# Keeping the split halves of the query/key weights in DRAM instead of splitting them again in each group

## The chip, the cores and the metric

The kernel runs on one core of a Trainium2 chip. The metric is the device time in microseconds of one execution; lower is better. TensorE (PE) multiplies matrices, VectorE (DVE), ScalarE (ACT) and GpSimd (POOL) work elementwise, and SyncE (SP) issues all transfers here.

## What is computed

A decoder layer over x of shape (16, 128, 256) in float32: attention with 16 heads of width 128, then a gated convolution, then a linear layer with binarised weights, each behind a layer norm and added to x.

```python
x = x + attn(layernorm(x), w_qkv, w_o)              # 16 heads of width 128, softmax
x = x + ssm_gate(ctx, ctx, layernorm(x), ssm, D)    # kv products, causal convolution over 256, times q
x = x + layernorm(x) @ binarised(weight).T + bias
```

## The kernel before

**Tiling.** The 16 sequences go in four groups of four (512 tokens). Each engine runs a stream of its own, written out by hand: group 0 ("first"), a hardware loop over groups 1 and 2 ("middle"), group 3 ("last") and a remainder ("after"). Within a group every engine walks the slots t = 0 to 15, one head of attention each. Slot t of TensorE holds the query and key projections of head t (`project_qk`, L827), the output product of head t-3 (`output_product`, L870), the scores of head t-1, the column sums of head t-2 (`column_sums`, L859) and the value projection of head t. The engines meet only through semaphores.

**Split operands.** A float32 product is made of three float32r products (`three`, L807): high half times high half, high times low, low times high. Each operand of these is split into a rounded high half and the remainder. For the query and key weights this is done by GpSimd in `split_head` (L331): w_hi at L339, w_lo at L342, both 128x512, once per head and group, 64 times in all. It reads w_raw, which SyncE fills in `load_head` (L251), two transfers per head. All three tiles hold two heads; head h uses the half h % 2. The value and output weights are split once, in group 0, by ScalarE (`prep_high`, L480, L482) and VectorE (`prep_low`, L674) from tiles that `load_prep` (L261) fills for two heads at a time.

**VectorE's slot.** vals_lo of head t-3 (L613, the output product waits for it), the reciprocal and product for probs of head t-2 (L596), probs_lo (L601, the column sums wait for it), then early pieces of the former group, the row maximum neg_max of head t-1 (L585), the weighing v_sb of head t-2 (L609), then late pieces.

**The gating of the former group** is mixed into slots 5 to 10 by the tables L70 to L74. VectorE takes the products of sequences 0 and 2 (`gate_part`, L224: eight instructions at L231 and seven at L235) and all sums over the products (`mix`, L629), GpSimd the products of sequences 1 and 3.

```python
MIX_EARLY = {5: [("gate", 0, 0), ("gate", 0, 1)], 6: [("mix", 0, 0)], 7: [("mix", 0, 1)], 8: [("gate", 2, 2)],
MIX_LATE = {5: [("gate", 0, 2)], 6: [("mix", 1, 0), ("mix", 1, 1)], 7: [("gate", 2, 0), ("gate", 2, 1)],
GATE_POOL = {6: [(1, 0), (1, 1)], 7: [(1, 2)], 8: [(3, 0)], 9: [(3, 1), (3, 2)]}
```

**SyncE's stream** in a group (L288): for each head h from 2 the weights; in group 0 also the prepared weights at odd h, and at h = 4, 6 and 8 the three steps that build the Toeplitz rows (`toeplitz_part`, L275: a small store, a 2 MB transfer from DRAM to DRAM, a 2 MB load); at h = 5 the next x, at h = 10 the next context, and at the end the next group's heads 0 and 1, x2 and the result y of the former group (`store_y`, L268).

Of the kernel before, what the change touches and what calls it, by code (L numbers as in the profile page):

```python
# [23 lines left out]
F32 = mybir.dt.float32  # L24
# [6 lines left out]
def decoder_layer(nc, x, ctx_in, w_qkv, w_o, ssm, skip, w_lin, bias, out):  # L31
    P = 128
    NSEQ, SEQ, DM = x.shape
    HD = P
    HEADS = w_o.shape[0] // HD
    PAIRS = HEADS // 2
    KC = DM // P
# [52 lines left out]
    with ctx:  # L90
# [6 lines left out]
        def sem(name):  # L97
            return ctx.enter_context(nc.semaphore(name))
# [18 lines left out]
        w_hi = sb("w_hi", [2, 2, KC, HD], FR)  # L117
        w_lo = sb("w_lo", [2, 2, KC, HD], FR)
# [53 lines left out]
        pad_sb = flat1[:, 2 * WB:2 * WB + 3 * P]  # L172
        skip_sb = sb("skip_sb", [1])
        pad_dram = nc.dram_tensor("padded_kernel", [CH, 3 * P], F32, kind="Internal")
        rows_dram = nc.dram_tensor("toeplitz_rows", [P, CH, 2 * P], F32, kind="Internal")

        bank_qk = [bank("bank_q"), bank("bank_k")]
# [5 lines left out]
        x_loaded = [sem("x_loaded0"), sem("x_loaded1")]  # L183
        x2_loaded, ctx_loaded = sem("x2_loaded"), sem("ctx_loaded")
        w_loaded = [sem("w_loaded0"), sem("w_loaded1")]
        prep_loaded = [sem("prep_loaded0"), sem("prep_loaded1")]
        lin_loaded, ssm_loaded = sem("lin_loaded"), sem("ssm_loaded")
        pad_stored, rows_stored, toeplitz_loaded = sem("pad_stored"), sem("rows_stored"), sem("toeplitz_loaded")
# [9 lines left out]
        w_hi_ready, w_ready = sem("w_hi_ready"), sem("w_ready")  # L198
        qk_done = [sem("q_done"), sem("k_done")]
# [19 lines left out]
        def after(eng, signal, count):  # L219

            if not isinstance(count, int) or count > 0:
                eng.wait_ge(signal, count)
# [25 lines left out]

        @block.sync
        def _(sp):  # L250
            def load_head(g, h):  # L251

                after(sp, w_ready, g * HEADS + h - 1)
                for m in range(2):
                    sp.dma_start(w_raw[:, h % 2, m], w_dram[m, :, :, h * HD:(h + 1) * HD]).then_inc(w_loaded[h % 2], 16)

            def load_x(g):
                for s in range(2):
# [28 lines left out]

            def group(kind, g, last):  # L288
                for h in range(2, HEADS):
                    load_head(g, h)  # L290
                    if kind == "first" and h % 2 == 1 and h // 2 + 1 < PAIRS:
                        load_prep(h // 2 + 1)
                    if kind == "first" and h in (4, 6, 8):
                        toeplitz_part(h // 2 - 2)
                    if h == 5 and not last:
                        sp.wait_ge(xT_ready, 2 * g + 2)
                        load_x(g + 1)
                    if h == 10 and not last:
                        sp.wait_ge(x_written, bank_turn(kind, g, ("ctx", 1)))
                        sp.dma_start(ctx_sb[:, :, :], ctx_dram[g + 1]).then_inc(ctx_loaded, 16)  # L300
                if not last:
                    load_head(g + 1, 0)
                    load_head(g + 1, 1)
                if kind != "first":
                    sp.wait_ge(y_biased, 2 * g)
                    sp.wait_ge(ln_ready[2], 2 * g)
                    sp.dma_start(x2[:, :, :], x_dram[g]).then_inc(x2_loaded, 16)
                    store_y(kind, g)

            load_x(0)  # L310
            load_head(0, 0)
            load_head(0, 1)
            load_prep(0)
            load_prep(1)
            sp.dma_start(ctx_sb[:, :, :], ctx_dram[0]).then_inc(ctx_loaded, 16)
# [12 lines left out]

        @block.gpsimd
        def _(pool):  # L330
            def split_head(g, h):  # L331

                r = h % 2
                after(pool, qk_done[1], g * HEADS + h - 1)
                pool.wait_ge(w_loaded[r], g * 16 * HEADS + 32 * (h // 2 + 1))
                raw = w_raw[:, r].rearrange("p m c n -> p (m c n)")
                hi = w_hi[:, r].rearrange("p m c n -> p (m c n)")
                lo = w_lo[:, r].rearrange("p m c n -> p (m c n)")
                nc.gpsimd.tensor_tensor(hi, raw, zero[:, :].to_broadcast([P, 2 * KC * HD]),  # L339
                                        ALU.add).then_inc(w_hi_ready, 1)  # L340
                pool.wait_ge(w_hi_ready, g * HEADS + h + 1)
                nc.gpsimd.tensor_tensor(lo, raw, hi.bitcast(F32), ALU.subtract).then_inc(w_ready, 1)  # L342

            def power(k, n, s):
# [52 lines left out]
            def group(kind, g, last):  # L397

                for t in range(2, HEADS + 2):
                    if kind != "first" and t == 5:  # L400
                        power(1, g - 1, 0)
                        power(1, g - 1, 1)
                    if t < HEADS and kind != "after":
                        split_head(g, t)
                    if t >= HEADS and not last:
                        split_head(g + 1, t - HEADS)
                    if kind != "first":
                        for q, part in GATE_POOL.get(t, ()):
                            gate(kind, g, q, part)
                        if t == 12:  # L410
                            for s in range(2):
                                power(2, g - 1, s)
                                if kind == "after":
                                    add_bias(kind, g, s)
                            if kind != "after":
                                add_bias(kind, g, 0)
                                add_bias(kind, g, 1)
                    if kind != "after":
                        steps = (10, 11, 13, HEADS + 1) if kind == "last" else (10, 11, 13, 14)
                        if t in steps:  # L420
                            products(kind, g, steps.index(t))
                    if t == 14 and not last:
                        power(0, g + 1, 0)
                        power(0, g + 1, 1)

            power(0, 0, 0)
            power(0, 0, 1)
            split_head(0, 0)
            split_head(0, 1)
            group("first", 0, False)  # L430
            with pool.Fori(1, LAST) as g:
                group("middle", g, False)
# [373 lines left out]
        def _(pe):  # L806
# [17 lines left out]
                                                   ln[:, 2 * s + b, c * P:(c + 1) * P], ident[:, :])  # L824
                return last

            def project_qk(g, h, m):  # L827

                if m == 0:
                    pe.wait_ge(w_ready, g * HEADS + h + 1)  # L830
                after(pe, qk_ready[m], g * HEADS + h)
                for c in range(KC):
                    if h == 0 and m == 0:
                        pe.wait_ge(xT_ready, 2 * g + c + 1)
                    last = three(bank_qk[m][:, :], w_hi[:, h % 2, m, c], w_lo[:, h % 2, m, c],
                                 xT_hi[:, c], xT_lo[:, c], c == 0, c == KC - 1)
                last.then_inc(qk_done[m], 1)
# [142 lines left out]
            def group(kind, g, last):  # L980
                for t in range(HEADS):
                    if kind != "after":
                        project_qk(g, t, 0)
                    write_bank(kind, g, (t, 0))
                    if kind != "after":
                        project_qk(g, t, 1)
                    if runs(kind, t - 1) and kind == "after":
                        scores(g, t - 1)
                    write_bank(kind, g, (t, 1))
# [49 lines left out]
```

## Time and profile before

| | us |
|---|---|
| median of 3 runs (621.21 to 622.48) | 622.2 |
| span of the profiled execution | 620.2 |
| TensorE busy | 558.5 (90%) |
| VectorE busy | 432.9 (70%) |
| GpSimd busy | 328.6 (53%) |
| ScalarE busy | 318.8 (51%) |
| moved by DMA | 34.47 MB, 56 GB/s |

The profile is of one execution. Its own time is given by its span, from the first to the last instruction, which stands 2.0 us below the median of the runs. Busy times are shares of the span over stages with different limits, so that a stretch has to be looked at by itself.

### The profile page before, as it was taken

Reading aid. Unit: us, or ns where it says so; the run is one execution under the profiler, and the core shown is the slowest. Engines: PE = TensorE matmul, PEld = TensorE weight load, DVE = VectorE, ACT = ScalarE, POOL = GpSimd, SP = SyncE. Lnnn points to the kernel's source line nnn. Section 1 sums busy time; section 2 is a strip of 40 time slices with the busy share of each in tenths; the row PEclk is TensorE's granted clock in tenths of the full one; section 3 lists DMA queues with packets and bytes.
Section 4 is the critical chain, followed back from the end, with each engine's and each line's share of the span. In section 5 each row is a group of like instructions: output and inputs, shape, how many; then the busy total and the mean of one; then the engine's idle time right before and its main releaser. Section 6 shows DMA issues by size and latency. Waiting matters only on the chain.

```text
span 620.2 us, 10103 instructions
## 1 busy us (share of the span) xinstructions
PE 558.5 (90%) x3272; PEld 490.6 (79%) x3272; DVE 432.9 (70%) x789; ACT 318.8 (51%) x954; POOL 328.6 (53%) x420
## 2 busy tenths in 40 slices
PE   3999999999969799999987799999996889998294
PEld 2788889998858688898877689898886778887194
DVE  5476564665788876666789985666689986645974
ACT  3567665565555456456544465655644356554100
POOL 4433675534475487453466685653456864802841
PEclk9999999999998999999998999999997989999677
DMA  8485321012102010032102100140111100100000
GB/s 261 148 231 186 103 69 34 1 53 69 43 26 60 26 35 20 17 119 61 38 19 67 34 17 18 33 118 21 33 35 34 32 20 18 53 34 1 0 1 34
DMA packets 50501, 34.47 MB, mean 56 GB/s; under 512 B 2816, under 2 KB 50336, under 8 KB 50336
## 3 DMA queue, kind: packets, MB, share of 16 engines
q1 hardware_dynamic: 50464, 34.00, 18.3%
q8 instruction: 20, 0.33, 0.2%
q14 instruction: 17, 0.14, 0.1%
HBM read 31.87 MB, written 4.22 MB: 58 GB/s over the span
## 4 chain that ended last, share of the span: by engine, by line
PE 59%; DVE 28%; ACT 7%; issue 4%; POOL 1%; DMA 0%; DVEq 0%; ACTq 0%
PE bank_s L856 7%; DVE kv_mem L231 5%; PE bank_o L809 4%; DVE kv_mem L235 4%; PE bank_o L811 4%; PE bank_o L810 4%; DVE vals_lo L613 3%; PE bank_v L809 3%; PE bank_v L810 3%; PE bank_q L809 3%; PE bank_v L811 3%; PE bank_q L811 3%; PE bank_q L810 3%; PE bank_k L811 3%; PE bank_k L809 3%
## 5 line engine op out<-in xcount | busy, mean ns | idle before, releaser
L457 ACT ACTIVATE probs<-bank_s,neg_max 128x128 f32<-128x128 f32 x256 | 90.6, 367 | 131.8 <-DVE neg_max L585 131.8
L339 POOL TENSOR_TENSOR w_hi<-w_raw,zero 128x512 fp32r<-128x512 f32 x64 | 73.5, 1148 | 97.2 <-PE bank_k L811 97.2
L809 PE MATMUL bank_o<-wo_hi,vals_hi 128*128 128x256 f32 x256 | 76.8, 300 | 25.1 <-DVE vals_lo L613 25.1
L342 POOL TENSOR_TENSOR w_lo<-w_raw,w_hi 128x512 fp32r<-128x512 f32 x64 | 94.9, 1483 | 5.0
L601 DVE TENSOR_TENSOR probs_lo<-probs,probs_hi 128x512 fp32r<-128x512 f32 x64 | 60.3, 942 | 40.8 <-ACT probs_hi L465 40.4
L364 POOL TENSOR_TENSOR kv_mem<-ctx_T 128x256 f32<-128x256 f32 (+7 forms) x128 | 61.1, 512 | 52.2 <-PE bank_x L930 28.0
L585 DVE TENSOR_REDUCE neg_max<-bank_s 128x4 f32<-128x512 f32 x64 | 44.0, 688 | 55.3 <-PE bank_s L856 55.1
L613 DVE TENSOR_TENSOR vals_lo<-v_sb,vals_hi 128x512 fp32r<-128x512 f32 x64 | 48.9, 764 | 40.7 <-ACT vals_hi L475 40.7
L809 PEld LDWEIGHTS bank_o<-wo_hi,vals_hi 128*128 128x128 f32 x256 | 50.2, 196 | 31.3 <-DVE vals_lo L613 30.1
L811 PE MATMUL bank_o<-wo_hi,vals_lo 128*128 128x256 f32 x256 | 74.0, 289 | 0.0
L810 PE MATMUL bank_o<-wo_lo,vals_hi 128*128 128x256 f32 x256 | 73.8, 288 | 0.0
L856 PE MATMUL bank_s<-qk 128*128 128x128 f32 x512 | 69.8, 281 | 0.6 <-ACT probs L457 0.6
L347 POOL TENSOR_TENSOR rstd<-veps,minus_half 128x2 f32<-128x2 f32 x24 | 19.2, 799 | 91.7 <-DVE veps L563 91.7
L465 ACT ACTIVATE probs_hi<-probs 128x512 fp32r<-128x512 f32 x64 | 40.6, 634 | 51.1 <-DVE probs L596 50.9
L856 PEld LDWEIGHTS bank_s<-qk 128*128 128x128 f32 x512 | 65.3, 198 | 1.1 <-issue 1.0
L231 POOL TENSOR_TENSOR gated<-conv,ln_T 128x256 f32<-128x256 f32 (+7 forms) x56 | 35.4, 675 | 34.4 <-ACT ln_T L514 17.5
L809 PE MATMUL bank_q<-xT_hi,w_hi 128*128 128x512 f32 x128 | 52.4, 409 | 1.1 <-POOL w_lo L342 1.1
L809 PE MATMUL bank_k<-xT_hi,w_hi 128*128 128x512 f32 x128 | 52.3, 409 | 0.0
L457 ACT ACTIVATION_READ_ACCUMULATOR probs<-bank_s,neg_max 128x1 f32 x256 | 52.1, 203 | 0.0
L596 DVE TENSOR_TENSOR probs<-probs,row_inv 128x512 f32<-128x512 f32 x64 | 50.0, 781 | 2.2
L810 PEld LDWEIGHTS bank_o<-wo_lo,vals_hi 128*128 128x128 f32 x256 | 50.3, 197 | 1.2
L809 PE MATMUL bank_v<-xT_hi,wv_hi 128*128 128x512 f32 x128 | 50.9, 398 | 0.0
(110 smaller groups left out, 1444.8 us busy)
## 6 DMA issues: line engine op xcount, KB each, us to landing
w_raw<-in_L_attn_w_qkv SPq DMA_DIRECT2D x128, 128.0 KB, 2.3
inputs<-in_x SPq DMA_DIRECT2D x8, 256.0 KB, 3.4
gated<-in_L_attn_w_qkv SPq DMA_DIRECT2D x8, 256.0 KB, 3.6
gated<-in_L_attn_w_o SPq DMA_DIRECT2D x8, 256.0 KB, 4.2
inputs<-in_ctx SPq DMA_DIRECT2D x4, 512.0 KB, 3.6
x<-in_x SPq DMA_DIRECT2D x4, 512.0 KB, 4.5
toeplitz_rows<-padded_kernel SPq DMA_DIRECT2D x1, 2048.0 KB, 12.7
toeplitz<-toeplitz_rows SPq DMA_DIRECT2D x1, 2048.0 KB, 8.0
```

Of the source, the lines that this page charges most:

```text
L231: last = eng.tensor_tensor(o[:, :, i:CI, i], pc[:, :, OFF[i]:OFF[i] + CI - i], qc[:, :, i:i + 1].to_broadcast([P, KC * CH, CI - i]), ALU.mult)
L339: nc.gpsimd.tensor_tensor(hi, raw, zero[:, :].to_broadcast([P, 2 * KC * HD]), ALU.add).then_inc(w_hi_ready, 1)
L342: nc.gpsimd.tensor_tensor(lo, raw, hi.bitcast(F32), ALU.subtract).then_inc(w_ready, 1)
L364: last = nc.gpsimd.tensor_tensor(o, k_i.to_broadcast([P, KC, QH * NB, CI - i]), k_j, ALU.mult)
L457: last = nc.scalar.activation(probs[:, b], bank_s[:, b * SEQ:(b + 1) * SEQ], ACT.Exp, bias=neg_max[:, h % 2, b:b + 1], accum_out=row_sum[: ...
L596: nc.vector.tensor_tensor(probs[:, :, :], probs[:, :, :], inv, ALU.mult).then_inc(divided, 1)
L601: nc.vector.tensor_tensor(probs_lo[:, h % 2], probs[:, :, :], probs_hi[:, h % 2].bitcast(F32), ALU.subtract).then_inc(probs_lo_ready, 1)
L613: nc.vector.tensor_tensor(vals_lo[:, :], v_sb[:, h % VBUF], vals_hi[:, :].bitcast(F32), ALU.subtract).then_inc(vals_lo_ready, 1)
L809: nc.tensor.matmul(out_, a_hi, b_hi, start=start, stop=False)
L810: nc.tensor.matmul(out_, a_hi, b_lo, start=False, stop=False)
L811: return nc.tensor.matmul(out_, a_lo, b_hi, start=False, stop=stop)
L856: last = nc.tensor.matmul(bank_s[:, s], qk[:, 0, r, s], qk[:, 1, r, s], start=True, stop=True)
```

## The change

In group 0 GpSimd splits each head as before, and SyncE stores both halves into a DRAM scratch, 256 KB each (`keep_head`). In later groups SyncE reads both halves straight into w_hi and w_lo (`load_split`), two transfers of 256 KB in place of two of 128 KB. The read waits for the key projection of head h-2, and TensorE waits for the read's semaphore in place of GpSimd's. In group 0 a split also waits until the store of head h-2 has landed, since it overwrites the same half of the tiles. Between group 0 and group 1 SyncE waits for all stores.

```diff
+        w_kept = nc.dram_tensor("split_weights", [HEADS, 2, P, 2 * KC * HD], F32, kind="Internal")
...
+            def keep_head(h):
+
+                sp.wait_ge(w_ready, h + 1)
+                for half, w in enumerate((w_hi, w_lo)):
+                    sp.dma_start(w_kept[h, half], w[:, h % 2].rearrange("p m c n -> p (m c n)").bitcast(F32)
+                                 ).then_inc(w_stored[h % 2], 16)
+
+            def load_split(g, h):
+
+                sp.wait_ge(qk_done[1], g * HEADS + h - 1)
+                for half, w in enumerate((w_hi, w_lo)):
+                    sp.dma_start(w[:, h % 2].rearrange("p m c n -> p (m c n)").bitcast(F32),
+                                 w_kept[h, half]).then_inc(w_back[h % 2], 16)
...
                 for h in range(2, HEADS):
-                    load_head(g, h)
+                    if kind == "first":
+                        load_raw(h)
+                        keep_head(h - 2)
+                    else:
+                        load_split(g, h)
...
+                if kind == "first":
+                    keep_head(HEADS - 2)
+                    keep_head(HEADS - 1)
+                    for stored in w_stored:
+                        sp.wait_ge(stored, 16 * HEADS)
                 if not last:
-                    load_head(g + 1, 0)
-                    load_head(g + 1, 1)
+                    load_split(g + 1, 0)
+                    load_split(g + 1, 1)
...
-            def split_head(g, h):
+            def split_head(h):
...
-                after(pool, qk_done[1], g * HEADS + h - 1)
-                pool.wait_ge(w_loaded[r], g * 16 * HEADS + 32 * (h // 2 + 1))
+                after(pool, qk_done[1], h - 1)
+                after(pool, w_stored[r], 32 * (h // 2))
+                pool.wait_ge(w_loaded[r], 32 * (h // 2 + 1))
...
-                    if t < HEADS and kind != "after":
-                        split_head(g, t)
-                    if t >= HEADS and not last:
-                        split_head(g + 1, t - HEADS)
+                    if t < HEADS and kind == "first":
+                        split_head(t)
...
-                if m == 0:
-                    pe.wait_ge(w_ready, g * HEADS + h + 1)
+                if m == 0 and kind == "first":
+                    pe.wait_ge(w_ready, h + 1)
+                elif m == 0:
+                    pe.wait_ge(w_back[h % 2], (g - 1) * 16 * HEADS + 32 * (h // 2 + 1))
```

`load_raw(h)` is `load_head(0, h)` under another name.

## Rows read from the trace of the kernel before

**Rows 1.** The page: busy times of the engines; busy tenths and clock in 40 slices.

```profile
PE 558.5 (90%) x3272; PEld 490.6 (79%) x3272; DVE 432.9 (70%) x789; ACT 318.8 (51%) x954; POOL 328.6 (53%) x420
...
PE   3999999999969799999987799999996889998294
...
PEclk9999999999998999999998999999997989999677
```

**Rows 2.** The list of waits: engine and line, releaser; us in total, times, longest.

```profile
PE bank_o L809 <- DVE vals_lo L613: 25.1, 12, 4.7
```

**Rows 3.** Timeline of TensorE, groups 1 and 3: start us, us, instruction, idle time before.

```profile
185.67 0.58 PE L809 MATMUL bank_o<-wo_hi,vals_hi 128*128 128x256 f32 x1 [4.70 <-DVE vals_lo L613]
...
205.09 0.39 PE L809 MATMUL bank_o<-wo_hi,vals_hi 128*128 128x256 f32 x1 [1.71 <-DVE vals_lo L613]
...
213.95 0.39 PE L809 MATMUL bank_o<-wo_hi,vals_hi 128*128 128x256 f32 x1 [1.14 <-DVE vals_lo L613]
...
498.62 0.39 PE L809 MATMUL bank_o<-wo_hi,vals_hi 128*128 128x256 f32 x1 [1.92 <-DVE vals_lo L613]
```

**Rows 4.** Timeline of VectorE, group 1, slots 5 to 8.

```profile
181.48 3.41 DVE L235 TENSOR_TENSOR kv_mem<-conv,ln_T 128x224 f32<-128x224 f32 x7
...
185.74 1.32 DVE L596 TENSOR_TENSOR probs<-probs,row_inv 128x512 f32<-128x512 f32 x1
...
200.07 4.08 DVE L231 TENSOR_TENSOR kv_mem<-conv,ln_T 128x256 f32<-128x256 f32 x8
...
207.83 2.68 DVE L235 TENSOR_TENSOR kv_mem<-conv,ln_T 128x224 f32<-128x224 f32 x7
```

**Rows 5.** Timeline of GpSimd, group 1, slots 5 and 6.

```profile
174.22 4.92 POOL L231 TENSOR_TENSOR gated<-conv,ln_T 128x256 f32<-128x256 f32 x8 [5.39 <-ACT ln_T L514]
179.10 1.05 POOL L339 TENSOR_TENSOR w_hi<-w_raw,zero 128x512 fp32r<-128x512 f32 x1
180.23 1.28 POOL L342 TENSOR_TENSOR w_lo<-w_raw,w_hi 128x512 fp32r<-128x512 f32 x1
181.47 3.60 POOL L235 TENSOR_TENSOR gated<-conv,ln_T 128x224 f32<-128x224 f32 x7
```

**Rows 6.** Busy time by stretch: PE, PEld, DVE, ACT, POOL; granted clock, DMA share, GB/s.

```profile
154.50:216.00 61.50, 53.52 (x293) 45.87 (x292) 51.92 (x95) 31.30 (x97) 35.34 (x45) 0.94 0.13 39
297.50:359.00 61.50, 52.72 (x299) 45.34 (x299) 52.87 (x96) 31.10 (x97) 35.65 (x45) 0.97 0.13 38
439.00:501.00 62.00, 53.42 (x292) 46.01 (x291) 52.89 (x96) 31.25 (x97) 36.26 (x45) 0.93 0.11 31
```

**Rows 7.** DMA issues: count, KB each, median us to landing.

```profile
inputs<-in_x SPq DMA_DIRECT2D x8, 256.0 KB, 3.4
...
toeplitz_rows<-padded_kernel SPq DMA_DIRECT2D x1, 2048.0 KB, 12.7
```

**Rows 8.** Busy time by stretch in group 0, columns as in rows 6.

```profile
10.00:70.00 60.00, 57.45 (x302) 48.93 (x301) 37.69 (x62) 39.15 (x111) 22.33 (x18) 1.00 0.64 198
30.00:43.00 13.00, 13.00 (x78) 11.56 (x77) 9.11 (x16) 8.09 (x23) 5.07 (x4) 1.00 0.82 241
```

**Rows 9.** Landing times of the transfers of lines 266 (w_o) and 273 (y), in turn.

```profile
DMA to landing us min/median/max: 3.5/4.2/7.7
...
DMA to landing us min/median/max: 2.1/3.2/4.7
```

**Rows 10.** Timelines of ScalarE, TensorE, GpSimd and TensorE in group 0 and after.

```profile
45.86 0.65 ACT L480 ACTIVATE wv_hi<-gated 128x512 fp32r<-128x512 f32 x1
...
47.46 0.64 ACT L465 ACTIVATE probs_hi<-probs 128x512 fp32r<-128x512 f32 x1
...
49.33 0.48 PE L865 MATMUL bank_c<-probs_hi,one_r 128*128 128x512 f32 x1
...
122.39 1.29 POOL L342 TENSOR_TENSOR w_lo<-w_raw,w_hi 128x512 fp32r<-128x512 f32 x1
...
134.94 0.49 PE L809 MATMUL bank_q<-xT_hi,w_hi 128*128 128x512 f32 x1
```

More of the change, by code:

```diff
@@ L185, in decoder_layer @@
         w_loaded = [sem("w_loaded0"), sem("w_loaded1")]
+        w_stored, w_back = [sem("w_stored0"), sem("w_stored1")], [sem("w_back0"), sem("w_back1")]
         prep_loaded = [sem("prep_loaded0"), sem("prep_loaded1")]
@@ L250, in _, with load_raw @@
         def _(sp):
-            def load_head(g, h):
-                after(sp, w_ready, g * HEADS + h - 1)
+            def load_raw(h):
+                after(sp, w_ready, h - 1)
                 for m in range(2):
                     sp.dma_start(w_raw[:, h % 2, m], w_dram[m, :, :, h * HD:(h + 1) * HD]).then_inc(w_loaded[h % 2], 16)
+            def keep_head(h):
[8 more added lines that the diff above has]
+                                 w_kept[h, half]).then_inc(w_back[h % 2], 16)
             def load_x(g):
@@ L310, in _ @@
             load_x(0)
-            load_head(0, 0)
-            load_head(0, 1)
+            load_raw(0)
+            load_raw(1)
             load_prep(0)
@@ L340, in split_head @@
                                         ALU.add).then_inc(w_hi_ready, 1)
-                pool.wait_ge(w_hi_ready, g * HEADS + h + 1)
+                pool.wait_ge(w_hi_ready, h + 1)
                 nc.gpsimd.tensor_tensor(lo, raw, hi.bitcast(F32), ALU.subtract).then_inc(w_ready, 1)
@@ L427, in _ @@
             power(0, 0, 1)
-            split_head(0, 0)
-            split_head(0, 1)
+            split_head(0)
+            split_head(1)
             group("first", 0, False)
@@ L825, in transpose_half, with project_qk @@
                 return last
-            def project_qk(g, h, m):
-                if m == 0:
-                    pe.wait_ge(w_ready, g * HEADS + h + 1)
+            def project_qk(kind, g, h, m):
+                if m == 0 and kind == "first":
+                    pe.wait_ge(w_ready, h + 1)
+                elif m == 0:
+                    pe.wait_ge(w_back[h % 2], (g - 1) * 16 * HEADS + 32 * (h // 2 + 1))
                 after(pe, qk_ready[m], g * HEADS + h)
@@ L982, in group @@
                     if kind != "after":
-                        project_qk(g, t, 0)
+                        project_qk(kind, g, t, 0)
                     write_bank(kind, g, (t, 0))
                     if kind != "after":
-                        project_qk(g, t, 1)
+                        project_qk(kind, g, t, 1)
                     if runs(kind, t - 1) and kind == "after":
```

## The prediction

> **What bounds the kernel now.** I read the page's busy line and slices first [rows 1]. TensorE is busy 90% of the span and reads 9 (at least 90%) in nearly every slice; GpSimd, from which the change takes work, is busy 53%. So the first thought is that GpSimd's work is covered. The reader should then look at where TensorE's slices dip: the head, the tail, and one dip in each of the three later groups, where the clock row dips too. A program group (4 sequences, 16 heads, one "slot" t per head) has its dip in slots 5 to 9, where the former group's gating is mixed in.
>
> The list of waits names the cause [rows 2]: the output product waits for VectorE's vals_lo 12 times, 25.1 us in all. TensorE's timeline of group 1 places them [rows 3]: 4.70, 1.71 and 1.14 us, beside 0.16 and 0.28 that are too small to show (8.0 together). Groups 2 and 3 repeat the pattern (4.70, 1.97, 1.96 and 4.71, 1.79, 1.92, with 0.16 each), 8.8 and 8.6, so 25.4 with the 0.28 of the column sums. Everywhere else from 30 us to 555 us TensorE sets the pace, at 6.87 us a slot.
>
> The third view is VectorE beside GpSimd in that stretch [rows 4, 5]. The same VectorE form has two lengths: the seven gate products of line 235 take 3.41 us beside GpSimd's own seven, and 2.68 us when only the first is caught behind a w_lo; probs takes 0.69 elsewhere and 1.32 when w_hi began first, vals_lo 0.69 or, in slot 8, 0.97. Such an operation waits until the running GpSimd instruction ends. The Trainium skill (SBUF — State Buffer, section "SBUF: two separate sides") calls this an exclusive lock, held for a whole instruction, against a DVE operation with two SBUF inputs; these rows agree.
>
> The fourth view is the granted clock by stretch [rows 6]: mean 0.94, 0.97 and 0.93 of 2.4 GHz over the three dips, while the slices between them read 9 [rows 1], and single stretches there 1.00. The clock fell to its lower level (1.2 GHz) after the 4.7 us waits and TensorE worked on at that level for some microseconds. 61.5 x 0.06 + 61.5 x 0.03 + 62 x 0.07 is 9.8 us; some 1.9 of that passed while TensorE stood idle anyway, so 7.9 us. **The loss that VectorE causes is 25.4 + 7.9 = 33.3 us.**
>
> **Part 1, the splits of groups 1 to 3 go.** 48 x (w_hi + w_lo). Where TensorE is the bound this is worth nothing: TensorE's own instructions cover it. It counts in two places of each group.
>
> Slot 5. From 174.22 to 185.07 us GpSimd never rests: eight gates (4.92), a split (179.10 to 181.47, 2.37), seven gates (3.60) [rows 5]. VectorE meanwhile wants eight and seven gates of its own, and both want the same access. I estimate VectorE's fifteen alone at 3.6 us (the last six of the 2.68 us group took some 1.3, plus 0.35 for the first; the eight of line 231 in proportion to their elements 1.95). The stretch of 10.8 us is then 3.6 of VectorE, 0.6 of probs_lo, 2.35 of the split and 4.3 of GpSimd's gates. Without the split both are through 2.3 us sooner and vals_lo with them: the 4.70 us wait becomes about 2.5. Against this stands that w_lo (180.23) lay beside the maximum and the weighing, which read PSUM and are not slowed. The same section of the Trainium skill says that only an operation of two SBUF inputs or a two-port mode is held. If nothing took its place, just w_hi's 1.1 us would be gained. But GpSimd's seven gates stand right behind it and move into that cover, so I take the full 2.3.
>
> Slots 6 to 9. In slot 6 probs loses its 0.63 and probs_lo 0.3. In slot 7 the split at 196.91 to 199.7 goes, so GpSimd's twelve gates left (about 3.0 alone) are nearly done when VectorE's eight begin at 200.07: these take about 2.4 and not 4.08 [rows 4], and vals_lo 0.65 and not 0.97: 1.9 us. In slot 8 a split had slowed probs_lo (1.35) and the first gate: 1.6 us, which ends the 1.14 us wait. The 1.71 us wait does not quite go: in slot 6 TensorE at the low clock had given VectorE a lead of about 1.3 us, and at the full clock it has none. I take 1.71 - 1.9 + 1.3, about 1.0.
>
> So each group keeps 0.2 + 2.5 + 1.0 = 3.7 us of waits, 11.1 in all. The clock: it fell once in a wait of 1.92 us (at 498.62 [rows 3]) and stayed up after four of 1.7 to 2.0, and fell in all three 4.7 us waits, once already 2 us into it. With 2.5 us I allow half of one drop of 2.8 us, 1.4. **Part 1: 33.3 - 11.1 - 1.4 = 20.8 us saved.** Bounds: without the hidden half of slot 5's split (3.6), with all the low clock kept (6.5 more) and the 1.0 us at 1.9 (2.7), 8 saved; with waits of 2.6 us a group in all and no drop, 25.5 saved.
>
> **Part 2, read-backs.** Two transfers of 256 KB per head replace two of 128 KB. Each is issued when the key projection of head h-2 is done, and wanted when head h starts: 4.1 us for the rest of that slot and 6.87 of the next, 11 us. The nearest row is inputs<-in_x, 256 KB, 3.4 us, plus two issues of 0.47: 4.4 [rows 7]. 6 us are over; the DMA share of those stretches is 0.11 to 0.13 [rows 6]. Cost nothing; if the cover went, each microsecond late is a microsecond of TensorE. On SP's queue the wait for qk_done is later than the old one for w_ready, by up to a slot; behind it are x, context, x2 and y. x2 is wanted only in slot 2 of the next group; nothing else is near its need. The waits on both engines stay one each.
>
> **Part 3, the first group.** Each head adds two stores of 256 KB, 8.4 MB in all, to a queue whose engines are busy 0.82 of 30 to 43 us [rows 8]. A split now waits for the store of head h-2 too. The store is issued right behind the raw load, 11 to 12 us ahead of the need, so what decides is the queue. The tight place is the padded-row transfer (12.7 us [rows 7]) with head 7's loads and prep(4) behind it. Prep(4) was issued at 37.5, the longest landing is 7.7 [rows 9], so it lands at about 45, and ScalarE wants it at 45.86 [rows 10]. Two stores more are 1.05 MB, 3.6 us at 294 GB/s (241 at share 0.82), which makes it 2.7 us late. Queued behind prep_high on ScalarE is probs_hi, ending at 48.1; probs_lo takes 0.7 and the column sums start at 49.33, so 0.6 is slack: TensorE loses 2.1. For prep(5), wanted at 60.37, the same sum comes out even. I take 2.0 us, between 0 and 8 (one such place for each of four preps).
>
> At the end of group 0 the split of head 15 ends at 123.7 and TensorE starts group 1 at 134.94 [rows 10]: 11.2 us. Two store issues 0.9, landing 3.2 (nearest: out<-y [rows 9]), two load issues 0.9, landing 3.4: 8.4. At the longest landing rows (4.7 for a store) still about 10. Cost 0, at the upper bound 3. The Trainium skill (DMA: Bandwidth & Descriptors, "Anatomy of one DMA") warns that the signal of a write to HBM can come surprisingly late; by its fit of 2.0 us plus the bytes at 436 GB/s the transfer is an estimated 2.6 us, and no stall either.
>
> **Sum:** -20.8 + 2.0 = -18.8 us on the profiled execution (span 620.2; the median of runs is 622.2, 2.0 around it): **603.4 us**.
>
> **Rivals.** (a) Only half comes: GpSimd's gates keep VectorE busy, the waits shrink but the low clock stays: 8 to 12 saved, 2 lost, 612 to 616, about 613. For it: GpSimd's gates are the larger part of slot 5's holding (8.5 against 2.4). Against it: GpSimd is never idle there, so its time must come out. Chance 0.22. (b) TensorE bounds all and what is taken from an engine with 1% of the chain gives nothing, while the first group gives back its 0 to 2: 622. Against it are the twelve waits. Chance 0.04. (c) Slower: the stores choke the first group's queue. Heads 0 to 9 add 5.2 MB before 70 us, and from 10 to 70 us the engines are free for 21.6 of 60 us (1 - 0.64) [rows 8]. At 241 GB/s (21.8 us) that just fits; at half that rate it overruns by 22 us, every split waits on its store, TensorE on the split: 623 to 626. It decides from about 125 GB/s down. Against it: y's 256 KB landed in 3.2 us, and the rows written and read at over 240. Chance 0.07. (d) The forecast, 0.67, from 596.5 to 608.
>
> The range runs from 596.5 (25.5 saved, the first group free) to 614, through half of (a); the rest of (a), (b) and (c) are left out, about 0.2. About 0.2% is what a measurement of this kernel can tell from no change. Faster 0.88, same 0.04, slower 0.08.
>
> **What would show it.** Right: GpSimd's w_hi and w_lo 16 times and not 64; slot 5's wait 2 to 3 us, slot 9's gone; mean clock in the dips 0.97 or more; no wait of TensorE between groups 0 and 1; ScalarE late by 2 to 3 us near 46 us. Wrong: waits of TensorE for w_lo or a DMA in the first group, slot 5 still over 4 us, or a read-back that ends a wait.

## The result and the profile after

The kernel after takes **598.5 us** (median of 4 runs, 598.25 to 598.62) against 622.34 for the kernel before on the same chip (4 runs, 621.21 to 622.86). The ratio is 0.9621 with a 95% interval of 0.9601 to 0.9641: 23.8 us saved, where 18.8 were forecast. The profiled execution took 598.62, with a span of 596.6 us; the span of before is 620.2, so the profiles differ by 23.6. In the listing after, lines 233 and 237 are the gates (231, 235 before), 365 and 368 the split (339, 342), 833 the first product of three (809), 637 vals_lo (613).

The page of the kernel after, busy line and clock row:

```profile
PE 551.0 (92%) x3272; PEld 485.7 (81%) x3272; DVE 395.7 (66%) x789; ACT 319.6 (54%) x954; POOL 202.6 (34%) x324
...
PEclk9999999999998999999998999999999999999686
```

GpSimd runs 96 instructions fewer (420 before [rows 1]): 48 times w_hi and w_lo. VectorE runs the same 789 and is busy 37 us less; the rows below show where single operations were held before and are not now. The clock row has an 8 in two of the three dips.

TensorE's timeline after, every wait over 0.1 us from 150 to 500 us (start us, us, instruction, idle time before and what ended it):

```profile
182.46 0.39 PE L833 MATMUL bank_o<-wo_hi,vals_hi 128*128 128x256 f32 x1 [2.13 <-DVE vals_lo L637]
...
200.04 0.38 PE L833 MATMUL bank_o<-wo_hi,vals_hi 128*128 128x256 f32 x1 [1.03 <-DVE vals_lo L637]
...
318.39 0.39 PE L833 MATMUL bank_o<-wo_hi,vals_hi 128*128 128x256 f32 x1 [2.14 <-DVE vals_lo L637]
...
335.87 0.39 PE L833 MATMUL bank_o<-wo_hi,vals_hi 128*128 128x256 f32 x1 [0.94 <-DVE vals_lo L637]
...
454.24 0.39 PE L833 MATMUL bank_o<-wo_hi,vals_hi 128*128 128x256 f32 x1 [2.13 <-DVE vals_lo L637]
...
470.75 0.39 PE L833 MATMUL bank_o<-wo_hi,vals_hi 128*128 128x256 f32 x1 [1.54 <-DVE vals_lo L637]
```

Six waits and 9.9 us stand where there were twelve and 25.1 [rows 2, 3]. The first of each group is 2.13 where it was 4.70, the second about 1.0 to 1.5, the third is gone.

VectorE's timeline after, slots 4 to 8 of group 1, beside [rows 4]:

```profile
167.05 1.38 DVE L593 TENSOR_SCALAR ln<-x,mv,rstd 128x256 f32<-128x256 f32 x4
...
174.42 4.42 DVE L233 TENSOR_TENSOR kv_mem<-conv,ln_T 128x256 f32<-128x256 f32 x8
...
179.96 1.85 DVE L237 TENSOR_TENSOR kv_mem<-conv,ln_T 128x224 f32<-128x224 f32 x7
181.73 0.68 DVE L637 TENSOR_TENSOR vals_lo<-v_sb,vals_hi 128x512 fp32r<-128x512 f32 x1
...
182.53 0.69 DVE L620 TENSOR_TENSOR probs<-probs,row_inv 128x512 f32<-128x512 f32 x1
...
195.71 3.67 DVE L233 TENSOR_TENSOR kv_mem<-conv,ln_T 128x256 f32<-128x256 f32 x8
```

GpSimd's timeline after, the same stretch, beside [rows 5]:

```profile
172.69 4.89 POOL L233 TENSOR_TENSOR gated<-conv,ln_T 128x256 f32<-128x256 f32 x8 [10.39 <-ACT ln_T L538]
177.53 3.42 POOL L237 TENSOR_TENSOR gated<-conv,ln_T 128x224 f32<-128x224 f32 x7
190.27 4.96 POOL L233 TENSOR_TENSOR gated<-conv,ln_T 128x256 f32<-128x256 f32 x8 [9.32 <-DVE ln L653]
195.19 3.99 POOL L237 TENSOR_TENSOR gated<-conv,ln_T 128x224 f32<-128x224 f32 x7
```

The seven products of VectorE take 1.85 and not 3.41, probs 0.69 and not 1.32 [rows 4]. But its first eight take 4.42 us as before, and GpSimd's fifteen are through in 8.26 us without a pause: the gates themselves are the rest of the wait. They also begin earlier: at 172.69, not 174.22 [rows 5].

The granted clock over the three dips (start:end, length, busy time of each engine, clock, DMA share, GB/s), beside [rows 6]:

```profile
150.00:212.00 62.00, 58.84 (x336) 51.26 (x335) 50.54 (x103) 34.08 (x107) 20.46 (x35) 0.97 0.27 85
292.00:350.00 58.00, 54.91 (x310) 47.42 (x309) 48.27 (x99) 32.78 (x100) 22.53 (x41) 0.97 0.25 81
432.00:492.00 60.00, 56.33 (x333) 48.66 (x333) 50.02 (x97) 34.21 (x109) 25.38 (x47) 1.00 0.21 68
```

The first group after, the stretches of [rows 8]:

```profile
10.00:70.00 60.00, 57.13 (x305) 48.58 (x304) 37.23 (x62) 39.42 (x111) 22.34 (x19) 1.00 0.85 283
30.00:43.00 13.00, 12.66 (x76) 11.13 (x75) 8.21 (x14) 7.55 (x20) 4.95 (x4) 1.00 1.01 311
```

The DMA share rose from 0.64 to 0.85 and from 0.82 to 1.01. TensorE shows no wait for a transfer; ScalarE waits for its prepared weights, which it did not before:

```profile
20.78 0.63 ACT L504 ACTIVATE wv_hi<-gated 128x512 fp32r<-128x512 f32 x1 [2.12 <-DMA gated<-in_L_attn_w_o]
...
31.52 0.63 ACT L504 ACTIVATE wv_hi<-gated 128x512 fp32r<-128x512 f32 x1 [0.97 <-DMA gated<-in_L_attn_w_o]
...
45.99 0.63 ACT L504 ACTIVATE wv_hi<-gated 128x512 fp32r<-128x512 f32 x1 [0.20 <-DMA gated<-in_L_attn_w_o]
```

**Where the 23.6 us came from.** A list of waits tells how long TensorE stood, not what a slot cost. The score products (x8, line 856 before, 882 after) come once a slot, so the distance of their starts is the slot's length on TensorE. Three marks of before, then the same of after:

```profile
167.11 1.06 PE L856 MATMUL bank_s<-qk 128*128 128x128 f32 x8
...
175.36 1.06 PE L856 MATMUL bank_s<-qk 128*128 128x128 f32 x8
...
188.40 1.91 PE L856 MATMUL bank_s<-qk 128*128 128x128 f32 x8
```

```profile
166.90 1.05 PE L882 MATMUL bank_s<-qk 128*128 128x128 f32 x8
...
174.69 1.06 PE L882 MATMUL bank_s<-qk 128*128 128x128 f32 x8
...
184.71 1.91 PE L882 MATMUL bank_s<-qk 128*128 128x128 f32 x8
```

From slot 4 to 5 that is 8.25 and 7.79, from 5 to 6 13.04 and 10.02. The table adds up such differences over the three later groups, for the two kernels and for experiments told below (us; the last row covers all sixteen slots):

```
slots       before   after  all splits  fills  head 6's  splits    gates    sums
                            back               split     outside   wait     later
4 to 5       24.70   23.37    24.65     23.36   24.25     23.36    23.36    23.37
5 to 6       39.19   28.76    38.95     31.79   31.97     28.78    20.61    20.61
6 to 7       25.76   25.70    24.87     25.26   26.30     25.64    31.26    23.79
7 to 8       26.98   24.95    27.57     26.85   24.67     24.94    22.62    24.26
8 to 9       28.02   21.26    28.00     21.25   21.26     21.19    21.34    21.39
9 to 10      23.46   22.83    23.22     22.88   22.87     22.84    25.27    25.23
10 to 11     29.51   27.95    29.47     27.93   27.95     29.39    27.92    27.90
12 to 13     28.61   27.94    28.58     27.92   27.91     28.58    27.90    27.91
all         418.07  394.59   417.16    399.11  398.97    396.52   392.11   386.39
```

Every slot that is left out agrees to 0.1 us. The three groups are 23.5 us shorter: 19.9 in slots 5 to 10, 1.3 from slot 4 to 5, and 2.2 in slots 10 to 13. What lies ahead of them is 0.2 shorter, what lies behind 0.1 longer (62.9 and 63.0; in the experiments the tail varies from 61.4 to 64.3, so that this table is sharper than the medians).

### The profile page after: what moved, and what is told of

It is laid out like the page before. It is cut to its first block, busy times and chain, and to the rows that moved or that the text cites. A ratio compares the mean times of both kernels' runs of the same rounds, so it can differ in the third digit from the quotient of the medians.

```text
span 596.6 us, 9940 instructions
## 1 busy us (share of the span) xinstructions
PE 551.0 (92%) x3272; PEld 485.7 (81%) x3272; DVE 395.7 (66%) x789; ACT 319.6 (54%) x954; POOL 202.6 (34%) x324
## 4 chain that ended last, share of the span: by engine, by line
PE 66%; DVE 21%; ACT 6%; issue 3%; DMA 1%; POOL 1%; SPq 0%; DVEq 0%; ACTq 0%
PE bank_s L882 7%; DVE kv_mem L233 5%; PE bank_o L833 4%; PE bank_o L835 4%; PE bank_o L834 4%; PE bank_q L833 3%; PE bank_q L835 3%; PE bank_q L834 3%; PE bank_v L834 3%; PE bank_v L833 3%; PE bank_v L835 3%; PE bank_k L835 3%; PE bank_k L833 3%; PE bank_k L834 3%; PE bank_x L954 3%
## 5 line engine op out<-in xcount | busy, mean ns | idle before, releaser
L390 POOL TENSOR_TENSOR kv_mem<-ctx_T 128x256 f32<-128x256 f32 (+7 forms) x128 | 63.5, 532 | 72.8 <-PE bank_x L956 38.7
L833 PE MATMUL bank_o<-wo_hi,vals_hi 128*128 128x256 f32 x256 | 74.6, 291 | 9.9 <-DVE vals_lo L637 9.9
L625 DVE TENSOR_TENSOR probs_lo<-probs,probs_hi 128x512 fp32r<-128x512 f32 x64 | 51.9, 811 | 44.1 <-ACT probs_hi L489 43.8
L637 DVE TENSOR_TENSOR vals_lo<-v_sb,vals_hi 128x512 fp32r<-128x512 f32 x64 | 45.9, 717 | 41.0 <-ACT vals_hi L499 41.0
L835 PE MATMUL bank_o<-wo_hi,vals_lo 128*128 128x256 f32 x256 | 72.5, 283 | 0.0
L833 PEld LDWEIGHTS bank_o<-wo_hi,vals_hi 128*128 128x128 f32 x256 | 48.5, 190 | 14.7 <-DVE vals_lo L637 13.5
L835 PE MATMUL bank_q<-xT_hi,w_lo 128*128 128x512 f32 x128 | 50.6, 395 | 0.0
L834 PE MATMUL bank_q<-xT_lo,w_hi 128*128 128x512 f32 x128 | 50.4, 394 | 0.0
L835 PE MATMUL bank_k<-xT_hi,w_lo 128*128 128x512 f32 x128 | 50.3, 393 | 0.0
L834 PE MATMUL bank_v<-xT_lo,wv_hi 128*128 128x512 f32 x128 | 50.3, 393 | 0.0
```

The costliest lines, as they stand in the source:

```text
L390: last = nc.gpsimd.tensor_tensor(o, k_i.to_broadcast([P, KC, QH * NB, CI - i]), k_j, ALU.mult)
L625: nc.vector.tensor_tensor(probs_lo[:, h % 2], probs[:, :, :], probs_hi[:, h % 2].bitcast(F32), ALU.subtract).then_inc(probs_lo_ready, 1)
L637: nc.vector.tensor_tensor(vals_lo[:, :], v_sb[:, h % VBUF], vals_hi[:, :].bitcast(F32), ALU.subtract).then_inc(vals_lo_ready, 1)
L833: nc.tensor.matmul(out_, a_hi, b_hi, start=start, stop=False)
L834: nc.tensor.matmul(out_, a_hi, b_lo, start=False, stop=False)
L835: return nc.tensor.matmul(out_, a_lo, b_hi, start=False, stop=stop)
```

## The experiments

Letters in the quoted expectations stand for ways in which a split can cost time: by what it holds on VectorE, by what it pushes back in GpSimd's queue, and by TensorE's dependence on it.

**All splits back, idle.** In the kernel after, GpSimd does 48 splits again at their old places, on a spare tile, with nobody waiting for them.

```diff
+            def idle_split(g, h):
+                after(pool, qk_done[1], g * HEADS + h - 1)
+                nc.gpsimd.tensor_tensor(junk, src, zero[:, :].to_broadcast([P, 2 * KC * HD]),
+                                        ALU.add).then_inc(junk_hi, 1)
+                pool.wait_ge(junk_hi, n + 1)
+                nc.gpsimd.tensor_tensor(junk, src, junk, ALU.subtract).then_inc(junk_lo, 1)
```

> The changed kernel with two GpSimd instructions of the old size (128x512, SBUF to SBUF) put back at each of the 48 old places in groups 1 to 3, behind the old wait for the key projection; nobody waits for what they write, and the weights still come from DRAM. Theory A (the splits cost through VectorE: they hold its SBUF operations and delay GpSimd's own gates): the whole gain goes, 619 to 623 us, with waits for vals_lo near 4.7, 1.8 and 1.5 us per group again. Theory C (TensorE gained from no longer depending on GpSimd's w_ready): stays at 598 to 600.

622.28 us, ratio 1.0013 (1.0002 to 1.0024) to the kernel before. The whole gain is gone, although TensorE takes its weights from DRAM. So TensorE's dependence on the split was worth nothing, and the read-backs bring nothing by themselves: GpSimd's instructions make the difference, and the table shows it in the same slots as before.

**Fills in place of splits.** A tiny addition and two fills of 128x512 stand where each split was. They take about half of a split's time on GpSimd and read almost nothing from SBUF.

```diff
+            def idle_fill(g, h):
+                after(pool, qk_done[1], g * HEADS + h - 1)
+                nc.gpsimd.tensor_tensor(pool_mark[:, :], zero[:, :], zero[:, :], ALU.add).then_inc(junk_hi, 1)
+                for r in range(2):
+                    nc.gpsimd.memset(w_raw[:, r].rearrange("p m c n -> p (m c n)"), 0.0).then_inc(junk_lo, 1)
```

> As the kernel with idle splits, but each of the 48 pairs is two memsets of 128x512 (they write SBUF and read none), behind a one-element addition that carries the wait. Theory A, if what holds VectorE is a GpSimd instruction that reads SBUF: VectorE's operations keep their short lengths, 598 to 603 us. If a write alone holds it too: a loss in proportion to the memsets' length. Theory B: the gates stand behind the fills as behind the splits, so a loss in proportion to their length whatever they touch, about 9 us per us of fill and head.

604.25 us, ratio 0.9706 (0.969 to 0.9722): 5.7 us over the kernel after. GpSimd's and VectorE's timelines, slot 5 and 6 of group 1:

```profile
179.02 0.98 POOL L379 MEMSET w_raw<- 128x512 f32 x2
179.97 3.52 POOL L239 TENSOR_TENSOR gated<-conv,ln_T 128x224 f32<-128x224 f32 x7
...
183.59 0.98 POOL L379 MEMSET w_raw<- 128x512 f32 x2
```

```profile
180.42 3.15 DVE L239 TENSOR_TENSOR kv_mem<-conv,ln_T 128x224 f32<-128x224 f32 x7
183.49 0.70 DVE L653 TENSOR_TENSOR vals_lo<-v_sb,vals_hi 128x512 fp32r<-128x512 f32 x1
...
184.31 0.69 DVE L636 TENSOR_TENSOR probs<-probs,row_inv 128x512 f32<-128x512 f32 x1
```

vals_lo begins 0.10 us ahead of the fills and takes 0.70. probs begins inside them and takes 0.69, as anywhere, where it took 1.32 beside w_hi [rows 4]: here a fill holds nothing. (The Trainium skill, SBUF — State Buffer, section "SBUF: two separate sides", limits the lock on an operation with two SBUF inputs to a GpSimd instruction that reads SBUF; this row agrees.) Yet the addition and the fills take 1.1 us in the queue, GpSimd's seven gates start that much later behind its eight, and VectorE's seven beside them take 3.15 and not 1.85. VectorE's first eight gain some of it back (3.53 us, 4.42 in the kernel after), so that the wait in slot 5 grows by only 0.44 us, to 2.57, and the second to 1.8; the clock is 0.97 in all three dips. The result is 1.3 us above the 598 to 603 of theory A. In the table the price stands from 5 to 6 (3.0) and from 7 to 8 (1.9), where GpSimd's gates are; from 4 to 5, 8 to 9, 10 to 11 and 12 to 13 fills cost nothing where splits did. A split costs in two ways: by what it holds, and by the gates that it pushes into VectorE's.

**One split.** Only head 6's idle split is back, the one that runs in slot 4, ahead of the gates (`idle_split` where t is 6).

> The changed kernel with one of the 16 splits per group put back, that of head 6, which lay beside the layer norm in slot 4 and was given no cost in the prediction. Theory A1 (it delays VectorE's normalising by about 1 us, then ScalarE's copy of ln_T, and so the start of the gates in slot 5 by 1.3 us): 3 x 1.2 us, 602 to 603. Rival (slot 4 is covered by TensorE, as the prediction had it): 598.5 within 0.5.

604.56 us, ratio 0.9726 (0.9699 to 0.9753): 3 splits of 48 cost 6 us (4.4 in the table, which the tail's clock doesn't touch), more than the 602 to 603 expected. Its timelines, VectorE, GpSimd and ScalarE:

```profile
167.60 2.34 DVE L608 TENSOR_SCALAR ln<-x,mv,rstd 128x256 f32<-128x256 f32 x4
```

```profile
167.21 1.61 POOL L381 TENSOR_TENSOR w_raw<-w_raw 128x512 f32<-128x512 f32 x1
174.20 5.02 POOL L234 TENSOR_TENSOR gated<-conv,ln_T 128x256 f32<-128x256 f32 x8 [5.38 <-ACT ln_T L553]
```

```profile
173.70 0.42 ACT L553 ACTIVATE ln_T<-bank_x 128x256 f32<-128x256 f32 x1
```

ScalarE's copy in the kernel after:

```profile
172.19 0.42 ACT L538 ACTIVATE ln_T<-bank_x 128x256 f32<-128x256 f32 x1
```

The split's second half (to 168.82) holds the first of VectorE's four layer-norm operations: the four take 2.34 us and not 1.38, as in the kernel before (2.34 at 167.62). The row maximum behind them starts at 169.86 and not 168.34, and ScalarE waits for it with its exponentials (3.32 us and not 2.16). Its copy of the transposed layer norm, ln_T, stands behind these, and GpSimd's gates wait for the copy: they start at 174.20 and not 172.69. Of these 1.51 us the slot itself began 0.35 later (score products at 167.25 and 166.90). TensorE transposed the layer norm in time; the delay came through ScalarE's queue. The wait in slot 5 grows from 2.13 to 3.0.

**Splits away from the gates.** 30 of the 48 idle splits are back, all but those of heads 5 to 10.

> As the kernel with the splits put back, but only 30 of the 48, those outside GpSimd's steps 5 to 10 of a group (so none beside the layer norm, the gates or their sums). Theory A: only place matters, 598 to 600 us. If work on GpSimd costs wherever it lies: 30/48 of the gain lost, 613.

602.13 us, ratio 0.9678 (0.9658 to 0.9697), 3.6 over the kernel after and 2.1 above the 598 to 600 of theory A: place counts for most of it, but not for all. The waits for vals_lo are those of after (9.9 us in 6). The table puts 1.4 us from 10 to 11 and 0.6 from 12 to 13, 1.9 in all; the profiled span is 3.3 longer, of which 1.1 is a lower clock in the tail (0.61 over its last 22 us, 0.68 over 21 in the kernel after). What happens from 10 to 11 can be seen in the kernel before; its GpSimd, VectorE and TensorE there:

```profile
227.19 1.50 POOL L339 TENSOR_TENSOR w_hi<-w_raw,zero 128x512 fp32r<-128x512 f32 x1
```

```profile
227.91 1.33 DVE L596 TENSOR_TENSOR probs<-probs,row_inv 128x512 f32<-128x512 f32 x1
```

```profile
229.89 0.51 PE L928 MATMUL bank_x<-kv_mem,toeplitz 128*128 128x144 f32 x2 [0.21 <-DVE x L672]
```

w_hi ends at 228.69, 0.78 us into probs, and probs ends 0.55 after it. x behind it is late, and TensorE waits. After, probs of that slot takes 0.69 and this wait is gone.

**Stores alone.** The kernel before, with the stores of the first group and a split's wait for them, no read-backs.

```diff
+                    if kind == "first":
+                        keep_head(h - 2)
...
+                if isinstance(g, int) and (g, h) < (1, 2):
+                    after(pool, w_stored[r], g * 16 * HEADS + 32 * (h // 2))
```

> The kernel before with the stores of group 0 alone: 8.4 MB written, each split of group 0 behind the store of head h-2, nothing read back, all 64 splits kept. If the stores cost what the prediction put (late preparation near 46 us): 624.2, 2.0 over before. If the queue takes them, as the trace after suggests (TensorE's group 0 is 0.3 us longer, its start 0.5 earlier): 622.2, within 0.5.

622.37 us, ratio 1.0005 (0.9993 to 1.0017). The 8.4 MB of stores cost nothing that can be measured.

**Half as many bytes again.** Each read-back is three transfers of 256 KB in place of two (the third goes to w_raw; TensorE waits for all), 37.7 MB in place of 25.2.

> The changed kernel with a third transfer of 256 KB ahead of each pair of read-backs (into the idle raw tile), and TensorE waiting for all three: 37.7 MB read back and not 25.2. Both theories: the read-backs have some 6 us to spare, so 598.5 within 0.6. If they were near the edge: a microsecond or more per head in places, 605 or more.

599.43 us, ratio 0.9651 (0.9626 to 0.9675), 0.3 above the expected margin, with an interval that overlaps that of after; the three groups take 394.28 us in its profile, 394.59 in that of after. So the read-backs are hidden, with room for half as many bytes again.

**GpSimd's gates wait for VectorE's.** With the splits gone, the gates are the rest of the wait. In the kernel after, those of sequences 1 and 3 wait until VectorE's of 0 and 2 are done:

```diff
+                    if kind != "after":
+                        pool.wait_ge(gated_ready[0], 2 * (g - 1) + (b + 1) // 2)
```

> The changed kernel with one wait more: GpSimd begins its gate products of a sequence pair only when VectorE's of that pair are done, so the two no longer overlap; no work is added or removed. Theory A: slot 5's wait of 2.13 us goes to under 0.5, slot 8's 0.9 to 1.5 mostly goes, the clock stays up: 598.5 - 3 x 3 - 3 = 585 to 590 us. Theory B (late gates are what costs): the gates are 5 us later, so 600 us or more. Theory C: no change, 598 to 600.

597.18 us, ratio 0.9599 (0.9581 to 0.9616), an interval that overlaps that of after. VectorE's timeline shows both the gain and where it went:

```profile
174.55 2.33 DVE L233 TENSOR_TENSOR kv_mem<-conv,ln_T 128x256 f32<-128x256 f32 x8
...
177.96 1.57 DVE L237 TENSOR_TENSOR kv_mem<-conv,ln_T 128x224 f32<-128x224 f32 x7
...
187.86 2.35 DVE L655 TENSOR_REDUCE ln<-gated 128x128 f32<-128x1024 f32 x2 [2.62 <-POOL gated L237]
```

Alone the fifteen products take 3.9 us, and the wait in slot 5 is gone: 20.61 us in the table, the pace of slots 0 to 2. But the sums of slot 6 need GpSimd's products, come 2.62 us late, and vals_lo behind them with them: TensorE waits 1.98 us a slot later. From 6 to 7 costs 5.6 us more, from 9 to 10 2.4. It missed its expectation (585 to 590).

**The same wait in the kernel before.**

> The kernel before with that same wait, the splits still on GpSimd. Theory A: the overlap of the gates goes from slot 5 (some 2.5 of the 4.7 us), the splits stay: 608 to 617 us. Theory B: the gates come later, and the splits of heads 7 to 10 stand behind the waiting gate in GpSimd's stream, so 622 to 635. Theory C: as the kernel before or slower, since w_ready comes later.

624.13 us, ratio 1.0036 (1.0024 to 1.0048), some 2 us slower, as theory B had it and not theory A. Its list of waits:

```profile
PE bank_q L811 <- POOL w_lo L342: 18.7, 7, 3.9
```

Here the split of the next heads stands in GpSimd's queue behind the waiting gates, and TensorE waits for it. The wait that takes 2.5 us off the three groups after the change adds 2.7 before it (420.74 in all, beside 418.07): that is the dependence of TensorE on GpSimd, which cost nothing before only because no wait stood ahead of the split.

**Gates spread over more slots.** The wait, and the tables changed so that VectorE's second set of products goes a slot later and the sums with it.

```diff
-    MIX_EARLY = {5: [("gate", 0, 0), ("gate", 0, 1)], 6: [("mix", 0, 0)], 7: [("mix", 0, 1)], 8: [("gate", 2, 2)],
-                 9: [("mix", 2, 1)], 10: [("mix", 3, 1)]}
+    MIX_EARLY = {5: [("gate", 0, 0), ("gate", 0, 1)], 6: [("mix", 0, 0)], 7: [("mix", 1, 0)], 8: [("gate", 2, 1)],
+                 9: [("mix", 2, 0)], 10: [("mix", 3, 0), ("mix", 3, 1)]}
```

(the late table: 6 ("mix", 0, 1); 7 ("mix", 1, 1), ("gate", 2, 0); 8 ("gate", 2, 2); 9 ("mix", 2, 1); GpSimd's second set waits for four sums and not three).

> The changed kernel with GpSimd's gates behind VectorE's of the same pair, and VectorE's table of pieces moved so that the sums over GpSimd's products come a slot later (slots 7 and 10) and its own second gate is spread over slots 7 and 8. In the run with the wait alone the gain of slot 5 was lost in slot 6, where the sum waited 2.6 us for GpSimd's gates. Theory A: no wait of TensorE over 0.5 us is left in the groups and the clock stays up, 585 to 589 us. If overlap is not what keeps VectorE late (rival: VectorE simply has too much work in slots 5 to 8): 594 to 598.

599.34 us (595.36 to 599.90), ratio 0.9637 (0.9623 to 0.9651): no gain, and far from the 585 to 589 expected. The profiled execution is the fastest of the five, 595.36, so what follows does not account for the median. In it no wait for vals_lo is left and the clock is 1.00 in all three dips, but the convolution now waits for GpSimd's products, 2.84 to 2.95 us in each group. TensorE's timeline:

```profile
214.42 0.51 PE L956 MATMUL bank_x<-kv_mem,toeplitz 128*128 128x144 f32 x2 [2.86 <-POOL kv_mem L390]
```

GpSimd's second set of gates runs from 201.79 to 210.81, and those products stand behind it. Its three groups take 392.1 us, 2.5 less than in the kernel after, and its tail 61.4 (63.0). What makes the other four executions 3 to 4.5 us longer is not shown.

**Sums later.** The wait again, VectorE's second set where it was (the gates of slot 7, the late table, and of slot 8, the early one), and only the sums that need GpSimd's gates moved from slot 6 to 7:

```diff
-    MIX_EARLY = {5: [("gate", 0, 0), ("gate", 0, 1)], 6: [("mix", 0, 0)], 7: [("mix", 0, 1)], 8: [("gate", 2, 2)],
+    MIX_EARLY = {5: [("gate", 0, 0), ("gate", 0, 1)], 6: [("mix", 0, 0)], 7: [("mix", 1, 0)], 8: [("gate", 2, 2)],
...
-    MIX_LATE = {5: [("gate", 0, 2)], 6: [("mix", 1, 0), ("mix", 1, 1)], 7: [("gate", 2, 0), ("gate", 2, 1)],
+    MIX_LATE = {5: [("gate", 0, 2)], 6: [("mix", 0, 1)], 7: [("mix", 1, 1), ("gate", 2, 0), ("gate", 2, 1)],
...
-                        pool.wait_ge(mix_ready, 8 * (g - 1) + 3)
+                        pool.wait_ge(mix_ready, 8 * (g - 1) + 4)
```

> As the kernel with spread gates, but VectorE's second gate stays together (slot 7 late, slot 8 early), so that GpSimd's fourth gate and the products behind it start 1.6 us sooner; in the run before, the first convolution waited 2.9 us for GpSimd's products. Theory A: that wait shrinks to 1.2 us, 0.3 us in slot 8, the clock stays up in most groups: 592 to 596 us.

**591.86 us** (591.29 to 592.84), ratio 0.9524 (0.9504 to 0.9544): faster than both kernels, 30 us under the one before, and a little better than the 592 to 596 expected. The list of waits has 2.9 us for vals_lo, and the dips run at full clock (the first is shown):

```profile
PE bank_o L835 <- DVE vals_lo L639: 2.9, 3, 1.0
```

```profile
150.00:212.00 62.00, 61.00 (x355) 52.55 (x354) 50.22 (x106) 36.65 (x114) 22.51 (x39) 1.00 0.26 86
```

**One wait only.** The same tables, but only the gates of sequence 1 wait.

> The same with the wait for the first pair of gates alone: GpSimd's fourth gate starts as soon as its buffer is free, beside VectorE's third. Theory A: the wait for the products goes, the overlap in slots 7 and 8 brings a wait for vals_lo of 1.5 to 2 us in slot 8 or 9: 593 to 598 us.

601.13 us, ratio 0.9659 (0.9629 to 0.9689). GpSimd's second set meets VectorE's in slot 7; VectorE's timeline:

```profile
194.13 4.36 DVE L233 TENSOR_TENSOR kv_mem<-conv,ln_T 128x256 f32<-128x256 f32 x8
```

4.36 us and not 2.35, and TensorE waits 3.1 us from 7 to 8, with the clock at 0.94 in each dip. It missed its expectation; both waits are needed.

## Why the prediction was right, and which of its steps missed

603.4 us was forecast, 596.5 to 614; the run gave 598.5. In the profiles the terms compare so (us saved, for the prediction's 18.8 and the 23.6 of the spans):

```
                                   forecast   measured (table, profiles)
Part 1: slots 5 to 10                20.8       19.9
slots 4 and 10 to 13                  0          3.6
Part 2: read-backs                    0          0   (8: 3 for 2 makes no difference)
Part 3: first group, boundary        -2.0        0.2
tail                                  0         -0.1
```

**Part 1, slot 5: the size came right by luck, through two errors.** The forecast took the full 2.35 us off the wait for the split inside the gates (4.70 to about 2.5; measured 2.13). With only head 6's split back the wait is 3.0. So the splits at the gates were worth 1.7, between the 1.1 for w_hi alone and the 2.35, and the other 0.9 comes from a split of slot 4 that was priced at nothing. That is the step that failed: "Where TensorE is the bound this is worth nothing". In slot 4 VectorE has four layer-norm operations ahead of the gating, and what holds them moves its start. One split a group there costs 4.4 us of the 23.5 in the table (0.9 from 4 to 5, 3.5 behind it). The wait that showed it was in the trace of before, but was called too small:

```profile
173.40 0.39 PE L809 MATMUL bank_o<-wo_hi,vals_hi 128*128 128x256 f32 x1 [0.16 <-DVE vals_lo L613]
```

It is 0.16 us, and the slot was longer by 0.44 (1.3 over three groups).

**Slots 10 to 13 were priced at nothing too**, and gave 2.2 us: the held probs and the late x above. With both places the change saves 3.6 us outside the slots that the forecast named.

**Slots 6 to 9.** The list of [rows 5] was read as if the two engines' gates added up: 10.8 us of holding made of VectorE's 3.6, GpSimd's 4.3 and the split. VectorE's fifteen alone take 3.9 (3.6 was near), but GpSimd's fifteen take 8.2 with VectorE's out of the way (4.61 and 3.59, in the version with later sums) and 8.3 beside them (4.89 and 3.42): GpSimd loses nothing, VectorE all. Hence the gates of slot 7 take 3.67 us and not the forecast 2.4, as GpSimd's still run to 199.18. The forecast 1.0 us of wait there came out (1.03, 0.94, 1.54) by luck, since TensorE, again at the low clock in slot 6 of two groups, gave VectorE a lead that the sum had not counted on; the 1.54 stands in the third, which ran at full clock.

**The clock.** One half of a drop, 1.4 us, was allowed. It fell behind the wait of slot 5 (2.13 and 2.14 us) in two groups of three; in group 1 (182 to 188 us, the same columns):

```profile
182.00:184.00 2.00, 1.54 (x9) 1.54 (x10) 1.27 (x4) 1.22 (x3) 0.00 (x0) 0.77 0.60 229
184.00:186.00 2.00, 2.00 (x12) 2.00 (x11) 1.74 (x2) 0.37 (x1) 0.00 (x0) 0.50 0.00 0
186.00:188.00 2.00, 2.00 (x10) 1.74 (x10) 1.35 (x3) 0.62 (x4) 0.00 (x0) 0.87 0.00 0
```

0.50 of 2.4 GHz is the lower level. 62 x 0.03 + 58 x 0.03 is 3.6 us over the dips, 9.9 before (the prediction's own sum, given there as 9.8); the term was mis-sized by 2.2.

**Part 2** held: medians of 2.6 and 2.9 us to landing for w_hi and w_lo (forecast 3.4, or 4.4 with the issues), and no wait of TensorE. **Part 3** was too dear by 2. It took the preparation loads as standing behind the 2 MB transfer in one line, so that the two stores' 3.6 us came on top. The w_o load of prep(4) was issued at 37.49 before and 38.77 after and landed 7.7 and 7.2 us later, at 45.2 and 46.0: 0.8 us later and not 2.7, of which ScalarE waited 0.20 (45.99). The 2 MB transfer itself took 12.1 us to land, 12.7 before, and the DMA moved 311 GB/s in that stretch where it had moved 241. The loads that ScalarE waited for longer lay earlier (2.12 and 0.97); TensorE shows one wait that it did not have before, 0.34 us in its column sums at 35.38. GpSimd waited for a store once, for 5.8 us before the split at 17.57, and TensorE shows no wait for that split. The stores landed in 2.8 and 3.1 us (medians; the longest took 7.7). The fit behind the prediction's estimate of 2.6 us is stated in the Trainium skill (DMA: Bandwidth & Descriptors, "Anatomy of one DMA — SWDGE (gpsimd) path") for transfers issued by GpSimd; those here are issued by SyncE, and measured 0.2 to 0.5 us more. At the boundary the last store was issued at 123.88 and the first read-back at 126.28, 8.5 us ahead of its use (134.74). One figure of the forecast is slightly off without consequence: 25.5 us off 622.2 is 596.7, not 596.5.

**The rivals.** (a), half only: its reason was sound, GpSimd's gates are the rest of the wait, but the recorded waits fell by 15 us and the clock's loss by 6. (b) falls with the result, (c) with the stores alone: at 311 GB/s they ran far above its 125. That the splits and nothing else made the gain, the idle splits show.

What stays open: why from 9 to 10 costs 2.4 us more where the gates wait (about 0.65 us of it, in one group, is a wait for GpSimd's products); what lengthens most executions of the kernel with spread gates; and how 6 us in the medians for one split divides between the 4.4 of the table and the clock in the tail.

## What to carry to other kernels

An engine that is idle half of the time can still cost its neighbour: count what its instructions hold and what they push back in its own queue, and look also at the slots ahead of the wait, since a late start of a stretch is paid at its end. Compare kernels by the distance of a marker that comes once per step; waits too small for the list show there. When a cover is taken away, ask which of the engine's other instructions moves in, and whether an order that was harmful before is now worth a trial: here a wait that cost 2 us before the change is part of a version some 6 us faster after it (6.6 in the medians, 6.0 by the ratios).

## What the runs showed of the hardware that was not expected

- Beside each other, VectorE's products slow to the pace of GpSimd's (eight in 4.42 us, alone 2.33) while GpSimd's keep theirs (eight in 4.89, 5.03 with VectorE's done).
- A split holds more than operations on two tiles: the four layer-norm operations, which read one tile and per-partition scalars, took 2.34 us where the first of them had to wait for it to end, and 1.38 without it.
- A share of 1.01 of the DMA engines at 311 GB/s over 13 us lengthened the landings in the first group by little: the w_o loads from a median of 4.2 to 5.4 us (longest 7.7 before, 7.2 after), the longest store took 7.7 us, and of the two 2 MB transfers one took 12.1 us (12.7 before), the other 9.2 (8.0).
- The clock was 1.00 during waits of 2.13 and 2.14 us in two groups and fell right behind them (mean 0.63 and 0.64 over the next 4.6 us); behind the same wait of the third group it stayed at 1.00.
